# Residual 3x3 convolutions of two images side by side, with quadrant matmuls on TensorE and direct first convolutions

### What does this kernel compute?

```python
# x: (16, 64, 64, 64) fp32, two images a core
for _ in range(3):
    t = relu(conv3x3(x, w1) + b1)
    x = x + (1/3) * (conv3x3(t, w2) + b2)
x = relu(x)
# then, per image with N = 64*64 pixels, 8 heads of 8:
qkv = qkv_w @ x;  q, k, v = split(qkv);  k, v = ln(k), ln(v)
kv = k.T @ v / N                 # over all pixels of the image
ret = q @ kv + x
u = gelu(o1_w @ ret)
out = gelu(o2_w @ u + x)
```

### What was edited?

- All first convolutions are direct; the Winograd form of the first convolution (four half images), with its drains, merges and its `relu_z`, is gone. `w1_planes` goes too.
- A row of the filter consists of six 64x64 blocks. Four are now one full 128x128 product at one shift; the other two are 64x64 products, in quadrants of the array that lie opposite each other. Image 1 has its even and odd pixels swapped on the partitions (x, output and a second, turned copy of w1), so its two sides fall on the other pair of quadrants. Sides of both images are issued in turn. In a first convolution the full products stay fp32r in three passes; the sides are plain fp32, once.
- Both images go through each step together (`both`, `prods`).
- Borders of ts are zeroed once; GpSimd does nothing in the steps any more. The first weights are loaded in three DMAs (with the turned copy, 1152 columns for 768), the first rows of x in two.
- The fold chain has two products on each image's path for four; two weight products ("turn", "join") are made early. The last chunk of "down" of image 1 is cut in two. The warm products of the end are gone.

```diff
+SIDES_IN = {0: ((ODD, EVEN, -1), (EVEN, ODD, 1)), 1: ((EVEN, EVEN, -1), (ODD, ODD, 1))}
+SIDES_OUT = {0: ((ODD, EVEN, -1), (EVEN, ODD, 1)), 1: ((ODD, ODD, -1), (EVEN, EVEN, 1))}
...
+    conv.0.0.0 conv.0.1.0 both.0.1 both.0.2 both.0.3 both.0.4 prods.0.0.1 turn prods.0.0.0 prods.0.0.2
+    prods.0.1.2 prods.0.1.1 prods.0.1.0 both.1.0 both.1.1 both.1.2 both.1.3 both.1.4 prods.1.0.1 prods.1.0.0
+    prods.1.0.2 prods.1.1.0 join prods.1.1.1 prods.1.1.2 both.2.0 both.2.1 both.2.2 both.2.3 both.2.4
+    prods.2.0.0 prods.2.0.1 prods.2.0.2 prods.2.1.1 prods.2.1.0 prods.2.1.2 project.0.0 project.0.1 project.1.1
+    project.0.2 project.0.3 project.1.0 outer.0.1 project.1.3 outer.0.0 outer.0.2 project.1.2 outer.0.3
+    fold.0.0 fold.0.1 up.0.0 up.0.1 outer.1.0 outer.1.1 down.0.0 down.0.1 outer.1.2 outer.1.3 up.0.2 fold.1.0
+    up.0.3 fold.1.1 down.0.2 up.1.0 up.1.1 down.0.3 up.1.2 down.1.0 up.1.3 down.1.1 down.1.2 down.1.4 down.1.3
...
+    merge.1.1.1.0 merge.1.1.0.0 ends.1.1.1.0 ends.1.1.0.0 update.1.1.0 update.1.0.0 x_low.2.1.0 x_low.2.0.0
+    merge.1.1.0.1 x_low.2.1.1 ends.1.1.0.1 x_low.2.0.1 merge.1.1.1.1 update.1.0.1 ends.1.1.1.1 update.1.1.1
...
             def direct(step):
+                singles = members(step)
...
+                terms = [(w, x, LEAD + (first + r) * PITCH, r) for w, x in PASSES for r in range(K)]
+                for single in singles:
+                    i = single[2]
+                    for n, (w, x, at, r) in enumerate(terms):
+                        mm(ps[:, CONV_BANK[single], 0:count], w1_part[w][:, i, r, 0:P],
+                           x_part[x][i][:, at:at + count], start=n == 0, stop=False)
+                for r in range(K):
+                    at, end = (LEAD + (row + r) * PITCH for row in (first, end_row))
+                    for side in range(2):
+                        for single in singles:
+                            i = single[2]
+                            rows, out_half, shift = SIDES_IN[i][side]
+                            last = mm(ps[out_half, CONV_BANK[single], 0:end - at],
+                                      w1_flat[i].rearrange("p (y e) -> p y e", y=K)[rows, r, P:W1_ROW],
+                                      xs[i][rows, at + shift:end + shift], start=False, stop=r == K - 1)
                 last.then_inc(conv_ready, 1)
 
             def products(step):
...
+                    for single in singles:
+                        i = single[3]
+
+                        full = w_planes[:, plane, CH * i:CH * i + P]
+                        mm(ps[:, CONV_BANK[single], columns], full,
+                           planes[PLANE_TILE[single[1:5]]][:, :, at:at + SLOTS], start=True, stop=False)
+                    for side in range(2):
+                        for single in singles:
+                            rows, out_half, shift = SIDES_OUT[single[3]][side]
+                            last = mm(ps[out_half, CONV_BANK[single], columns], w_planes[rows, plane, W2_ROW - CH:],
+                                      planes[PLANE_TILE[single[1:5]]][rows, :, at + shift:at + shift + SLOTS],
+                                      start=False, stop=True)
                 last.then_inc(conv_ready, 1)
```

More of the change, by code:

```diff
@@ L45 @@
 WARM_BANK = 7
+FOLDS = 2
 HEADS, HD = 8, 8
@@ L87 @@
[L87 to L91, removed]
@@ L118 @@
[L118 to L122, removed]
@@ L123 @@
[L123 to L131, removed]
+    x_low.0.1.0 w1_low.1 w1_low.0 x_low.0.0.2 x_low.0.0.1 x_low.0.1.1 x_low.0.0.0 x_low.0.0.3 x_low.0.1.3
+    x_low.0.1.2 rest w2_planes spread.1.0.0.0 spread.1.0.1.0 spread.1.0.0.1 spread.1.0.1.1 merge.1.0.1.0
@@ new lines @@
+    x_low.2.0.3 x_low.2.0.2 x_low.2.1.2 x_low.2.1.3 spread.1.2.0.0 spread.1.2.1.0 spread.1.2.1.1 spread.1.2.0.1
+    merge.1.2.0.0 merge.1.2.1.0 ends.1.2.0.0 ends.1.2.1.0 update.2.0.0 update.2.1.0 merge.1.2.0.1 merge.1.2.1.1
+    ends.1.2.0.1 ends.1.2.1.1 update.2.0.1 deviation.0.1 deviation.0.0 update.2.1.1 normalise.0.1 deviation.1.1
+    deviation.0.2 deviation.0.3 normalise.0.0 normalise.0.2 normalise.0.3 deviation.1.0 fold_out.0.0
+    deviation.1.3 fold_out.0.1 deviation.1.2 fold_out.0.2 normalise.1.0 normalise.1.1 normalise.1.2
@@ L141, in count_of, with members, ready_of @@
     return found
-CONV_READY = count_of(PE_ORDER, "conv", "prod")
+def members(step):
+    if step[0] == "both":
+        return [("conv", step[1], i, step[2]) for i in range(OWN)]
+    if step[0] == "prods":
+        return [("prod", 1, step[1], i, *step[2:]) for i in range(OWN)]
+    return [step]
+def ready_of(order):
+    found, count = {}, 0
+    for step in order:
+        if step[0] in ("conv", "both", "prods"):
+            count += 1
+            found.update(dict.fromkeys(members(step), count))
+    return found
+CONV_READY = ready_of(PE_ORDER)
 PROJ_READY = count_of(PE_ORDER, "project")
@@ L181, in place_banks @@
     for step in PE_ORDER:
[L182 to L191, removed]
+        if step[0] in ("conv", "both", "prods"):
+            for single in members(step):
+                banks[single] = at
+                before[single] = [user[at]] if at in user else []
+                user[at] = single
+                at = (at + 1) % CONV_BANKS
     return banks, before, user
@@ L303, in conv_attention @@
         ps = ctx.enter_context(nc.psum_tensor("ps", [P, 8, BANK], F32))
-        first_weights = sem("first_weights")
+        w1_in = [sem(f"w1_in{r}") for r in range(K)]
+        x_top = sem("x_top")
         rest_weights = sem("rest_weights")
@@ L312, in conv_attention @@
         w1_low_made = sem("w1_low_made")
-        w_planes_made = [sem(f"w{k + 1}_planes_made") for k in range(2)]
+        w_planes_made = sem("w2_planes_made")
         setup_step = sem("setup_step")
@@ L378, in t_needed, with twice, stage_part, wait_w1 @@
         def t_needed(s, i, h):
-            if (s, i) in WINOGRAD:
-                return [("relu_z", s, i, n) for n in range(HALVES)]
             return [("relu_t", s, i, c) for c in ((0, 1, 2) if h == 0 else (2, 3, 4))]
+        def twice(columns):
+            return columns.rearrange("p (a c) -> p a c", a=1).broadcast_to([columns.shape[0], 2, columns.shape[1]])
+        def stage_part(i, c):
+            chunk, first, rows = part_of(i, c)
+            return stage_chunk(i, chunk)[:, first:first + rows, :]
+        def wait_w1(engine, i):
+            for n in ((0, 1), (2,))[i]:
+                engine.wait_ge(w1_in[n], 16)
+        def load_w1(engine, n):
+            edges = (0, W1_ROW, FIRST_AT["w1_turned"].start, FIRST_WIDTH)
+            at = slice(edges[n], edges[n + 1])
+            engine.dma_start(first_w[:, at], first_in[:, at]).then_inc(w1_in[n], 16)
+        def load_rows(engine, first, landed):
+            at = LEAD + (1 + first) * PITCH
+            engine.dma_start(xs[0][:, at:at + TOP_ROWS * PITCH], x[:, 0, first:first + TOP_ROWS, :].rearrange(
+                "p r s -> p (r s)")).then_inc(landed, 16)
         def load_x(engine, i, c):
@@ L391, in _ @@
         def _(sp):
-            sp.dma_start(first_w[:, :], first_in).then_inc(first_weights, 16)
-            for i in range(OWN):
-                for c in range(C1_CHUNKS):
-                    if (i, c) != (0, 0):
-                        load_x(sp, i, c)
+            for n in range(2):
+                load_w1(sp, n)
+            load_x(sp, 1, 0)
+            load_w1(sp, 2)
+            for c in range(1, C1_CHUNKS):
+                for i in range(OWN):
+                    load_x(sp, i, c)
             sp.dma_start(rest_w[:, :], rest_in).then_inc(rest_weights, 16)
@@ L401, in _ @@
                     sp.wait_ge(y_ready, Y_READY[step])
-                    sp.dma_start(out[:, i, C1_ROWS * c:C1_ROWS * (c + 1), :], stage_chunk(i, c)).then_inc(stored, 16)
-            sp.wait_ge(stored, 16 * OWN * C1_CHUNKS)
+                    chunk, first, rows = part_of(i, c)
+                    first += C1_ROWS * chunk
+                    sp.dma_start(out[:, i, first:first + rows, :], stage_part(i, c)).then_inc(stored, 16)
+            sp.wait_ge(stored, 16 * len(Y_READY))
         @block.gpsimd
@@ L568, in link, with transform_weights @@
                 dve.wait_ge(setup_step, linked)
-            def transform_weights(k, raw, factor):
+            def transform_weights(raw, factor):
                 first, middle, last_row = (raw[:, r] for r in range(K))
-                one, two, three, four, zero, five = (w_planes[k][:, n] for n in range(PLANES))
+                one, two, three, four, zero, five = (w_planes[:, n] for n in range(PLANES))
                 total, weighted = w_total[:, 0], w_total[:, 1]
-                earlier = DVE_ORDER[:DVE_ORDER.index((f"w{k + 1}_planes",))]
-                if (f"w{2 - k}_planes",) in earlier:
-                    dve.wait_ge(w_planes_made[1 - k], 1)
+                earlier = DVE_ORDER[:DVE_ORDER.index(("w2_planes",))]
                 if merges := sum(step[0] == "merge" for step in earlier):
@@ L634, in spread @@
```

(125 more changed lines are left out.)

287 lines of the change are left out of this document (133 added, 154 removed).

### What did one profiled run look like?

The page is one execution under the profiler, slowest core; times in us unless marked ns, Lnnn a source line. Parts: engine busy times, 40 slices in busy tenths (PEclk is TensorE's granted clock), DMA queues, the critical chain, the costliest instruction groups (busy, mean ns, idle before and its releaser), DMA issues.

```text
span 203.6 us, 3030 instructions; the slowest of 8 cores (200.5 to 203.6 us)
## 1 busy us (share of the span) xinstructions
PE 194.1 (95%) x1066; PEld 162.6 (80%) x1066; DVE 176.3 (87%) x348; ACT 91.2 (45%) x160; POOL 10.2 (5%) x84
## 2 busy tenths in 40 slices
PE   7499999999999999999999999999999999799992
PEld 4259998888889998888999988889999988665430
DVE  0399988879999999999998999999999999996422
ACT  2421223454163212353416044379686339991293
POOL 7000000000000000000002000000010000000000
PEclk9999999999999999999999999999999999999999
DMA  5880000000000000000000000000000000000046
GB/s 124 238 271 6 3 0 2 0 0 0 0 3 0 2 3 0 2 0 0 0 0 3 0 0 0 0 2 3 0 3 0 0 0 5 0 3 0 0 175 237
DMA packets 2606, 5.52 MB, mean 27 GB/s; under 512 B 288, under 2 KB 288, under 8 KB 2592
## 3 DMA queue, kind: packets, MB, share of 16 engines
q1 hardware_dynamic: 2448, 5.07, 7.8%
q10 hardware_dynamic: 144, 0.27, 0.6%
HBM read 3.25 MB, written 2.10 MB: 26 GB/s over the span
## 4 chain that ended last, share of the span: by engine, by line
PE 72%; DVE 15%; issue 5%; DMA 3%; ACT 2%; POOL 0%; DVEq 0%; POOLq 0%; ACTq 0%
PE ps L855 33%; PE ps L834 24%; PE ps L946 4%; PE ps L937 4%; PE ps L822 4%; DMA xs<-in_x 3%; DVE xs L715 3%; DVE std L720 2%; DVE m L686 1%; DVE z L706 1%; DVE sums L684 1%; ACT ts L481 1%; PE ps L892 1%; PE ps L872 1%; PE ps L905 1%
## 5 line engine op out<-in xcount | busy, mean ns | idle before, releaser
L855 PE MATMUL ps<-planes,w_planes 128*128 128x256 f32 (+1 forms) x384 | 84.7, 380 | 0.0
L855 PEld LDWEIGHTS ps<-planes,w_planes 128*128 128x128 f32 x384 | 72.0, 188 | 11.8 <-issue 0.2
L481 ACT ACTIVATE ts<-ps,first_w 128x429 f32<-128x429 f32 (+1 forms) x20 | 11.8, 611 | 34.8 <-PE ps L834 34.8
L834 PE MATMUL ps<-x_high,w_high 128*128 128x430 f32 (+1 forms) x114 | 25.9, 362 | 0.0
L834 PE MATMUL ps<-x_high,w_low 128*128 128x430 f32 (+1 forms) x114 | 25.1, 355 | 0.0
L834 PE MATMUL ps<-x_low,w_high 128*128 128x430 f32 (+1 forms) x114 | 25.0, 354 | 0.0
L507 ACT ACTIVATE m<-ps 128x512 f32<-128x512 f32 x24 | 14.2, 599 | 23.8 <-PE ps L855 23.7
L834 PEld LDWEIGHTS ps<-x_high,w_high 128*128 128x128 f32 x114 | 21.2, 188 | 1.5 <-issue 0.5
L834 PEld LDWEIGHTS ps<-x_high,w_low 128*128 128x128 f32 x114 | 21.3, 188 | 0.7
L834 PEld LDWEIGHTS ps<-x_low,w_high 128*128 128x128 f32 x114 | 21.3, 188 | 0.6
L653 DVE TENSOR_TENSOR stepped<-ts 128x1056 f32<-128x1056 f32 x12 | 15.0, 1251 | 0.0
(11 more groups left out here) (120 smaller groups left out, 239.0 us busy)
## 6 DMA issues: line engine op xcount, KB each, us to landing
out<-x_stage SPq DMA_DIRECT2D x8, 256.0 KB, 2.3
xs<-in_x SPq DMA_DIRECT2D x7, 264.0 KB, 8.4
rest_w<-in_rest_in SPq DMA_DIRECT2D x1, 672.0 KB, 9.5
first_w<-in_first_in SPq DMA_DIRECT2D x1, 385.0 KB, 6.6
xs<-in_x ACTq DMA_DIRECT2D x1, 264.0 KB, 6.8
```

What stands on the lines that cost most here:

```text
L481: nc.scalar.activation(ts[i][:, 1 + first:1 + end, :].rearrange("p r s -> p (r s)"), ps[:, CONV_BANK["conv", s, i, c], 0:(end - first) * P ...
L834: last = mm(ps[:, CONV_BANK[step], 0:count], w1_part[w][:, r, slot, :], x_part[x][i][:, at:at + count], start=n == 0, stop=n == len(terms) ...
L855: last = mm(to, w_planes[k][:, plane, P * slot:P * (slot + 1)], tile[:, :, at:at + width], start=slot == 0, stop=slot == 1)
```

### How long did it take before?

| | |
|---|---|
| time, median of 3 | 206.34 us |
| profiled execution: time, span | 205.48 us, 203.6 us |
| PE busy, instructions | 194.1 us (95%), 1066 |
| DVE busy, instructions | 176.3 us (87%), 348 |
| ACT busy | 91.2 us (45%) |
| chain that ended last | PE 72%, DVE 15%, issue 5%, DMA 3% |

### Did it help?

Change in run time: +7.5%.

The changed kernel takes 221.13 us (median of 4 runs, 220.55 to 222.72), 1.0746 times the kernel before (95% interval 1.0711 to 1.0782; 206.2 us, now the median of 4), where 203 us were forecast. Executions in which the cores of one die ran longer than the others at a lower granted clock are left out of every time in this document, which leaves one execution each for the run without sides and for the run with 64 products without use. The profiled execution took 221.26 us with a span of 219.5 us on its slowest core (core 5), 203.6 us before.

A forecast was written before the change was run, and what follows sets the result against it. TensorE was taken to bound the steps: about 139 us of work, 12 less, plus stalls at two turns put the last product at 153 to 157 us; a 45 us tail gave a span near 200, time 203 us, range 194 to 215.

The forecast's parts named there:

- The gain that was to pay for it, on TensorE: In the steps: TensorE needs about 139 us after the change, 12 us less than before.
- Four quadrants at once: Sides on TensorE: four 64x64 quadrants work at once, so sides take 16 + 32 us, not about 190 in a row.
- The rival, two at once: Sides on TensorE: only two quadrants work at once, adding up to 48 us, about 250 us; slower had 0.28 overall.
- Changes of tile size: TensorE going between full products and quadrants: 5 to 10 us in all.
- the prediction's milder way to the other side: Costlier turns and tile changes make 212 us; slower had 0.28 overall.
- The first chunk: Start of the convolutions on TensorE: 2 us in the sum for after the change.
- The 151 us: TensorE before the change: products and direct chunks come to about 151 us.
- 139 us after: TensorE after: full products 32, fp32r passes 49, sides 16 + 32, first chunk 2, tile changes 5 to 10 us.
- Stalls at the turn: Between steps, DVE's 11.5 us of work outlasts 8 to 9 us of products: 3 to 5 us at each of two turns.
- The tail: Behind the last product: grows from 34 to about 45 us, with statistics of both images some 15 us more on DVE.
- a last product at 153 to 157 us: End of the Winograd products: 153 to 157 us, near 169.5 us before.

### Why was the prediction wrong?

A side is one of the two 64x64 products that complete the full 128x128 product of a filter row or plane. A plane of both images is two full products and four sides of the second convolution, in fp32. A chunk of both is 18 full matmuls in fp32r and twelve sides of a first convolution. The tail is all that lies behind the last product of the planes.

**The outcome.** 221.13 us for 206.2 us. In the profiled executions the span of the slowest core grew by 15.9 us (203.6 to 219.5): the stretch up to the last Winograd product became 1.5 us shorter (169.5 to 168.0 us), and the tail behind it 17.4 us longer (34.1 to 51.5 us). On all eight cores the tail was 34.1 to 35.4 us and is now 49.0 to 51.5 us. The main cause is the tail: the order side by side puts the statistics of both images behind the last product, where the staggered order did all of image 0's relus, projections, squares, sums and normalisations under the products of image 1. With three of image 0's four chunks left out of the statistics, the tails shrank to 42.0 to 43.8 us, 6.6 us by the medians, and the kernel took 214.62 us in one run. The gain that was to pay for it, on TensorE, did not come.

In the chain that ended last, the first "up" product begins 10.0 us behind the last Winograd product before, and 27.2 us behind it after; from there to the end it is 24.1 and 24.3 us. So the whole growth lies between the last product and the first "up", with the statistics. The "up" of the chain, before, then all engines behind the last product (PE, PEld, DVE, ACT), before and after:

```profile
179.53 1.98 PE ps L937 x4
...
169.50:203.60 34.10, 28.68 (x256) 17.18 (x256) 21.45 (x45) 21.70 (x37) 0.00 (x0) 1.00 0.17 63
...
168.00:219.50 51.50, 37.72 (x302) 25.25 (x298) 33.58 (x60) 33.87 (x58) 0.00 (x0) 0.76 0.11 42
```

**Four quadrants at once: right.** The prediction took it from the pace of 64-row and 64-column tiles. With twice as many sides in a row, four more fp32 sides of 256 columns cost 0.43 us, as much as one full product. The rival, two at once, would have cost 0.86.

**Changes of tile size: the term that failed first.** They were priced at 5 to 10 us in all, without a row to size them by. With half of the changes in the second convolution left out, two planes of both images took 2.92 us for 3.32, and the kernel 213.12 us for 221.13. That is 0.40 us for one round from full products to quadrants and back. The changed kernel makes 36 such rounds in the second convolutions, 14 us, and 15 more in the chunks of the first ones behind the very first. In such a chunk of both images the full part takes 3.73 us, where six groups at the 0.59 us of a row without changes make 3.54, and the twelve sides 2.32 us, where a quarter of their full price is 2.17 (0.72 us each, from 0.43 for 256 columns to 430): 0.34 us a round, some 5 us. Together about 20 us instead of 5 to 10. That this might cost more was the prediction's milder way to the other side, at 212 us. The Trainium skill, in "TensorEngine Tiling (Array Packing)", Key Properties, says that changing the tiling mode, not just the tile, drains the engine; by that rule each plane pays twice, and the trace agrees, with about 0.2 us at each side.

**The first chunk: 2 us forecast, 7.3 measured.** The 151 us that the prediction gave for TensorE before leave the first chunk out (6.5 us), while its 139 us after hold it at 2 us. It is in plain fp32 and in two pieces, from 4.83 to 13.05 us with 0.9 us of waiting:

```profile
8.08 6.96 PE L822 MATMUL ps<-xs,first_w 128*128 128x429 f32 x12 [3.04 <-DMA xs<-in_x]
14.54 1.66 PE L834 MATMUL ps<-x_high,w_high 128*128 128x430 f32 x6
...
4.83 0.87 PE L855 MATMUL ps<-xs,first_w 128*128 128x198 f32 x2
...
13.05 0.85 PE L881 MATMUL ps<-x_high,w_high 128*128 128x430 f32 x3
```

(the first two lines before, the others after). The whole of the convolutions, from their first matmul to the last product with waits and other matmuls taken out, is 157.4 us of TensorE before and 156.3 after: 1 us less and not 12. The 156 are 36 x 1.66 = 60 us of planes, 83 us for 14 chunks of both images at up to 6.05, 4.3 us for the one chunk of image 1 alone, 7.3 us for the first, and 1.5 us lost to a low clock at 102 to 106 us. The quadrants alone are a gain: with the old full-size products put back in the new order the kernel took 237.66 us in one run, 16.5 us more. Nearly all of it is in the first convolutions (7.1 us a chunk of both for 6.05; 1.73 us a plane for 1.66). It pays for making direct the two first convolutions that were Winograd: 24 products at 0.44 us, 10.6 us an image, became five chunks at 3.0 us, 15 us.

**Stalls at the turn: in another place.** Two stalls of 3 to 5 us were forecast where the next step's chunks wait for the merges. There was no wait there. The product phases had become longer (10 us a half instead of 8 to 9), which leaves less for the merges' 11.5 us to show; that this was the reason is not tested. The waits stood inside the products, 1.4, 1.9 and 1.4 us, for the planes of DVE and a drain of ACT, with 0.3 us more at a chunk: 5 us in all. That this comes near the lower end of the forecast's 6 to 10 us is luck.

**The tail: right in kind, too small in size.** 45 us were forecast, with 15 us more work for DVE. It was 51.5 us on the slowest core, and DVE had 12 us more (21.5 to 33.6 us behind the last product). Two things were missing.

- The sum counted DVE's work. But each chunk of the statistics goes ACT (relu), TensorE, ACT (copy and squares), DVE (sums), ACT (root), DVE (normalise), and ACT is as full as DVE there (33.9 and 33.6 us busy). The chain of waits behind the last product, whole lines, start and length, up to the first "up":

```profile
169.97 0.10 ACT squares L592
170.07 0.69 issue
170.76 0.60 ACT m L571
171.37 0.52 ACT x_stage L576
171.88 0.50 ACT m L571
...
174.75 2.08 DVE std L757 x2
...
177.67 1.14 ACT x_stage L576 x2
178.81 0.02 issue
178.83 1.28 ACT L599
...
195.21 3.78 PE ps L1016 x4
```

  Squares wait for the drain of the last product, two reductions on DVE follow, and only then come the relus of image 0's last chunks and the load of the root's table, 1.28 us, which lay at 142.8 us before, under the products. The 6.6 us of three chunks make 2.2 us a chunk, so the four of image 0 account for some 9 us of the growth, an estimate scaled from three chunks to four. The growth is 15 us on the median core and 17 on the slowest. What the other 6 us are was not taken apart: no run put the stagger back with the quadrants kept.
- The clock. TensorE, idle for 2.0 us from 170.0 us and with little to do after that, ran at the 1.2 GHz level from 174 to 191 us. Up to 184 us this cost nothing that could be won back: with small products without use in the first gaps the clock stayed at 2.4 GHz until then and the kernel took 222.4 us. Later it costs a little. With all gaps filled, the cores that kept the full clock to the end had tails of 49.3 to 50.0 us, as six cores of the changed kernel have (49.0 to 49.9 us); its two slowest have 51.1 and 51.5 us. On the slowest the clock fell again at 194 to 201 us, and the first two "up" products took 3.78 us there, where two "down" of the same size took 1.9 us on core 0 at full clock. About 2 us of its tail are the clock's. That the kernel before kept its clock is not due to its own products without use: without them it took 204.36 us in one run, at full clock.

**In sum.** Forecast: a last product at 153 to 157 us and a tail of 45. Measured: 168.0 us, with the changes of tile size 12 us and the first chunk 5 us dearer than the middle of the forecast's sum, and a tail of 51.5 us. That the part up to the last product still ends 1.5 us earlier than before has other reasons: its first matmul starts 3.2 us earlier (4.83 for 8.08 us) and the projections of image 0, 4.1 us of TensorE, moved behind it; with the 1.1 us less of convolutions these make 8.4 us, against 5.0 us of waits, 0.9 us for the first weights and 0.9 us for the two weight products made early.

### What carries over to other kernels?

Price a product in small tiles by the round, not by the product: work out how often the engine goes from full size to quadrants and back, and batch the sides so that it happens seldom. Here one round cost about as much as a full fp32 product of 256 columns, which ate the whole gain where a round held two full products and four sides, and left one where it held 18 and 12. Before putting two independent streams in step, ask what the stagger did at the end: the last stage of one stream was running under the first stages of the other. And a tail that alternates between two engines is not the busy time of one of them.

### What did the runs show of the hardware?

- A change of tile size costs about 0.2 us each way (two planes of both images 2.92 us for 3.32 with one round less), while sides in the four quadrants run fully at once: four more in 0.43 us.
- The granted clock fell to 1.2 GHz after an idle stretch of only 1.9 to 2.0 us, with TensorE busy before it and again behind it. In the steps of core 5 it was idle from 99.5 to 101.4 us, and the clock was low from about 102.4 to 105.8 us: the two full products of a plane then took 2.00 us for 1.06. Other cores of the same execution, idle for the same 1.9 us, kept the clock, so such a gap does not always do it. In the tail it was idle from 170.0 to 172.0 us, and the clock was low from 174 us on, also in the run that kept it busy without a pause behind 172 us.

```profile
101.00:102.00 1.00, 0.58 (x3) 0.56 (x4) 0.46 (x2) 0.91 (x3) 0.00 (x0) 1.00 0.00 0
102.00:103.00 1.00, 1.00 (x11) 0.42 (x9) 0.97 (x2) 0.00 (x0) 0.00 (x0) 0.71 0.00 0
103.00:104.00 1.00, 1.00 (x9) 0.49 (x2) 1.00 (x4) 0.00 (x0) 0.00 (x0) 0.50 0.00 0
```

- Products without use can do harm: once the clock is down they take nearly twice as long and push back the real work. 48 of them took 20 us (0.42 us each, where 20 at full clock took 4.7 us, 0.23 each), and the kernel 233.99 us for 221.13.
